# Attention maxima moved behind the next scores, with the order written down as strings

**Trace summary.** One profiled execution on the slowest core, in us unless ns is written; L12 is line 12 of the kernel. 1 busy time (PEld: TensorE's weight loads), 2 busy tenths in 40 slices (PEclk: granted clock), 3 DMA queues, 4 the chain that ended last, 5 costly groups with the idle time before them and its releaser, 6 DMA issues.

```text
span 974.1 us, 15892 instructions
## 1 busy us (share of the span) xinstructions
PE 918.0 (94%) x6214; PEld 392.7 (40%) x6214; DVE 614.4 (63%) x993; ACT 479.1 (49%) x656; POOL 280.4 (29%) x382
## 2 busy tenths in 40 slices
PE   4999999999989998889999898999999998999998
PEld 3556545444425444224534222243432221445444
DVE  7993446657777787777787767668775650252231
ACT  3651441243174331876332598843229999632340
POOL 4766361342044320123330011124101001252240
PEclk9999999999999999999999999999989999999999
DMA  7000140060000500000140000000000000000000
GB/s 267 1 1 1 44 65 1 2 109 1 1 2 2 102 8 1 2 1 2 44 66 1 23 2 2 1 1 1 1 22 2 1 2 1 2 1 1 22 1 22
DMA packets 19770, 20.22 MB, mean 21 GB/s; under 512 B 3057, under 2 KB 18417, under 8 KB 19697
## 3 DMA queue, kind: packets, MB, share of 16 engines
q1 hardware_dynamic: 18048, 17.76, 8.3%
q10 hardware_dynamic: 1648, 1.44, 0.5%
HBM read 12.78 MB, written 6.29 MB: 20 GB/s over the span
## 4 chain that ended last, share of the span: by engine, by line
PE 80%; ACT 7%; DVE 7%; issue 5%; DMA 0%; ACTq 0%; POOL 0%; DVEq 0%; POOLq 0%
PE ps L1159 13%; PE ps L1161 12%; PE ps L1160 12%; PE ps L1188 11%; PE ps L1354 9%; PE ps L1307 7%; PE ps L1189 5%; ACT inter L791 5%; PE ps L1335 5%; DVE sg L1099 2%; DVE sg L1096 2%; PE ps L1146 1%; PE ps L1262 1%; PE ps L1270 1%; PE ps L1278 1%
## 5 line engine op out<-in xcount | busy, mean ns | idle before, releaser
L791 ACT ACTIVATE inter<-ps 128x1024 f32<-128x1024 f32 (+3 forms) x320 | 266.3, 898 | 136.4 <-PE ps L1335 134.9
L1099 DVE TENSOR_REDUCE sg<-ps 128x2 f32<-128x1024 f32 (+3 forms) x222 | 226.8, 1042 | 51.1 <-PE ps L1307 31.6
L801 ACT ACTIVATE wreg<-ps,gelu_in 128x512 f32<-128x512 f32 x112 | 77.1, 688 | 259.1 <-PE ps L1161 259.1
L682 POOL TENSOR_TENSOR inter<-wreg,inter 128x512 f16<-128x512 f32 x112 | 129.3, 1157 | 233.5 <-ACT inter L771 233.4
L968 DVE SCALAR_TENSOR_TENSOR wreg<-ps,kappa,wreg 128x512 f32<-128x512 f32 x128 | 95.7, 747 | 132.8 <-PE ps L1161 129.2
L1188 PE MATMUL ps<-wd,inter 128*128 128x512 f16 x512 | 171.0, 380 | 0.0
L1354 PE MATMUL ps<-inter,v 128*17 128x512 f32 (+3 forms) x1280 | 151.9, 546 | 6.3 <-issue 4.0
L675 POOL TENSOR_SCALAR_AFFINE_SELECT inter<-inter 128x256 f32<-128x256 f32 x128 | 51.4, 408 | 362.3 <-ACT inter L791 360.9
L1096 DVE TENSOR_REDUCE sg<-ps 128x1 f32<-128x512 f32 (+3 forms) x196 | 114.1, 627 | 54.5 <-PE ps L1307 37.3
L1189 PE MATMUL ps<-wd,inter 128*128 128x256 f16 x512 | 139.6, 273 | 0.0
L1307 PE MATMUL ps<-kreg,qreg 48*128 48x512 f16 (+3 forms) x640 | 109.3, 354 | 19.3 <-DVE sg L1099 7.7
(11 more groups left out here) (131 smaller groups left out, 845.5 us busy)
## 6 DMA issues: line engine op xcount, KB each, us to landing
qk_split<-oT SPq DMA_DIRECT2D x4, 1024.0 KB, 4.1
kreg<-qk_split SPq DMA_DIRECT2D x24, 128.0 KB, 4.4
qreg<-qk_split SPq DMA_DIRECT2D x24, 128.0 KB, 7.1
out_x<-xres SPq DMA_DIRECT2D x4, 512.0 KB, 3.0
xres<-in_L_attn_x SPq DMA_DIRECT2D x3, 512.0 KB, 8.8
kreg<-in_L_ffn_gate_W_packed SPq DMA_DIRECT2D x4, 256.0 KB, 6.3
kreg<-in_L_ffn_up_W_packed ACTq DMA_DIRECT2D x4, 256.0 KB, 7.3
kreg<-in_L_ffn_down_W_packed SPq DMA_DIRECT2D x1, 1024.0 KB, 10.1
```

The source lines that it names most:

```text
L682: pool.tensor_tensor(inter[:, 1, u, :], prod_ring[:, u % 3, :], inter[:, 0, u, :], ALU.subtract).then_inc(s_inter, 1)
L791: act.activation(p_slot(pair)[:, :, 0:w // P, :], ps[:, 512 * b:512 * b + 1024].rearrange("p (a k q) -> p a k q", a=2, q=P)[:, :, 0:w // P ...
L1099: dve.tensor_reduce(m_part[:, r, part, col:col + 9:8], both[:, :, 0:width], AX.X, ALU.max).then_inc(s_slot_read, 1)
```

**Old kernel.**

- median of 3 runs: 975.6 us (974.34 to 976.14)
- profiled execution: 975.82 us, span 974.1 us
- TensorE (PE) busy: 918.0 us, 94% of the span
- VectorE (DVE) busy: 614.4 us, 63%
- ScalarE (ACT) busy: 479.1 us, 49%
- scores, L1335: 110.6 us in 640 matmuls
- maxima, L1307: 109.3 us in 640 matmuls
- weighted values, L1354: 151.9 us in 1280 matmuls
- exponentials, L791: 266.3 us in 320 instructions

**Computes.**

```python
x = x + 0.5 * ffn(layernorm(x))          # gate, up, gelu, down; hidden width 2048, 4-bit weights
x = x + attention(layernorm(x))          # 16 heads of 16, causal softmax over 2048 keys
x = x + 0.5 * ffn(layernorm(x))
```

**Patch.** The order is no longer computed. A string of letters for each entry of `MAIN` names the items in turn (s scores, p weighted values, m the next of maxima, negate and rows, c attention's output chain, f feed-forward, n statistics, t transpose, q and v projections), and the banks are dealt out as before. In attention, no max unit stands right behind weighted values any more: 54 units go behind the scores that follow. Letters m behind p that are left stand for negate and rows. The numbers of items, their shapes and the engines' code are the same.

```diff
+        PLAN = (
...
+            "mmpssmsspsmspsmspmmsspmmsspsmspsmmspsmmspsmspsmmspsmspsmmspsmspsmp",
...
+            ("mpssmsmspsmspsmspsmspmmsspsspsmmspsmmspsmspsmmmspsmspsmspsmspsmmspsmspsmmspsmspsmspsmspsmmsp"
+             "smspsmspsmspmmsspmmsmspsmspsmmspsmspsmspsmp"),
...
         def the_order():
...
-            def attention(c):
-                nonlocal pe, act, solo, ring
...
-                        scores()
-                        if hp == 0 and pv_next < t - 1:
-                            pv()
-                        credit = fill_attention(bank_end[pair_bank[pairs] if pairs < len(pair_bank) else 0],
-                                                credit + pace(n, (t, hp)))
...
+            queues = {"s": iter(scores), "p": iter(values), "m": iter(maxima), "c": iter(chain),
...
+            for (stretch, k), plan in zip(MAIN, PLAN):
+                turn, ring = 0, 0
...
+                for letter in plan:
+                    kind, n, u = next(queues[letter])
+                    at = None
+                    if kind in SLOTTED and stretch == "ffn":
+                        at, turn = ((4, 5), (6, 7))[turn], 1 - turn
+                    elif kind in SLOTTED:
+                        at = tuple(5 + (ring + a) % 3 for a in range(2 if kind == "max" else 1))
+                        ring += len(at)
+                    order.append((kind, n, u, at))
             return order
```

More of the change, by code:

```diff
@@ L221, in max_units @@
                     for q in range(TPC) for part in range(c + 1) for hp in range(2)]
+        PLAN = (
+            "fnfffffftfffqqfvfffnffffffffffffmmfmmfmmffmmfmftfmffmfmmfmfmmfmfmmfffmmfmmfmfmmfmfmm",
+            ("fnffmfmfmfmmftffmfqqfvmfmfmmfnffmfffffffffmmfmfmfmfmfmmfmfmtfmfmfmmffmmfmffmmfsmfmfsmmfsmfmf"
+             "mmfmf"),
+            "mmpssmsspsmspsmspmmsspmmsspsmspsmmspsmmspsmspsmmspsmspsmmspsmspsmp",
+            ("fpnfccffcfcfccfcfcfcfccfcftfmfqqnfvfmmfffmmfmfmfmmfmfmfmmfmfmfmmffmfmfmmtffmfmmffmmffmmfmfsm"
+             "fmmfsmfmmfsmfmfmmf"),
+            ("mpssmsmspsmspsmspsmspmmsspsspsmmspsmmspsmspsmmmspsmspsmspsmspsmmspsmspsmmspsmspsmspsmspsmmsp"
+             "smspsmspsmspmmsspmmsmspsmspsmmspsmspsmspsmp"),
+            ("fpnfccffcfcfccfcfcfcfccfcftfmfqqnfvfmfmfmmfmfmfmfmmffmfmfmfmfmmfmffmmfmtfmfmfmfmmfmfmfmmfmfm"
+             "fsmmfsmfmmfsmfmfmmf"),
+            ("pssmsmmspsspmmsspsmmspsmspsmspsmspsmspsmmspsmspsmspsmspsmspsmspsmmspsmspsmspsmspsmspsmspsmsp"
+             "smspsmmspsmspsmspsmspsmmspsmspsmmspsspmmsspsmmspsmspsmspsmmspsmspsmspsmspsmmspsmspsmspsmspsm"
+             "spsmspsmspsmp"),
+            ("fpmmfcfcfcfcfcfcfccffccfcfcmfmfmmnfffmfmfmffmfmfmfmmfffmmfmfmfmfmfmtfmfmmfmmffmmffmmfmfmfsmm"
+             "fsmfmfsmfmmfmf"),
+            ("mpssmsmspsmspsmspsmspsmmspsspsmmspsmspsmspsmspsmspsmspsspsmspsmspsmspsmspsmspsmspsmspsmspsms"
+             "psmspsmspsmspsmspsmspsmspsspsspsmspsmspsmspsmspsmspsmspsmspsmspsmspsmspsmmspsspsmspsspsspssp"
+             "sspsspsspsspsspsspsspsspsspsspsspsspsspsspsspsp"),
+            "fpfccffccffccfcfcfcfccfcfffnfffffffffffffffffftffffffffffffffff",
+            "ffffffffffffffffffffffffffffffffffffffffffffffff",
+        )
@@ L223, in the_order @@
         def the_order():
             order = []
[L229 to L237, removed]
-            for n in range(NGRP):
-                todo += [("max", n, u) for u in max_units(n // NG, n % NG)] + [("negate", n, None), ("rows", n, None)]
@@ L240, in the_order @@
[L240 to L341, removed]
-                            pv()
[L343 to L366, removed]
-                        if lead and pairs < lead and max(bank_end[0], bank_end[1], end.get(("in", steps[pairs // 2][0]), 1e9)) <= pe - 0.3 \
-                                and m >= 2:
-                            scores()
-                        fill_ffn()
@@ L372, in scores @@
-            def scores():
-                nonlocal act, pairs
-                t, hp = pairs // 2, pairs % 2
-                _, c, _, j = steps[t]
-                w, b = CT - max(0, P * (j - TPC * c)), pair_bank[pairs]
-                run("rows", 0.03 + w / 2400, max(bank_end[b], bank_end[b + 1]))
-                act = bank_end[b] = bank_end[b + 1] = max(act, pe + LAG) + 0.18 + 2 * w / 1207
-                exp_end.append(act + 0.55 * (j >= TPC * c))
-                order.append(("scores", t, hp, None))
-                pairs += 1
@@ L383, in pv @@
-            def pv():
-                nonlocal pe, act, pv_next, pv_in_bank
-                n, c, g, j = steps[pv_next]
-                w, last = CT - max(0, P * (j - TPC * c)), j == TPC * (c + 1) - 1
-                ready = max(exp_end[2 * pv_next + 1], max(pv_in_bank, bank_end[4]) if j == 0 else 0.0)
-                run("columns", 0.03 + 4 * w / 2400, ready)
-                order.append(("pv", pv_next, last, None))
-                if last:
-                    act = end["copy", n] = pv_in_bank = max(act, pe + LAG) + 0.62
-                pv_next += 1
@@ L394, in pace @@
-            def pace(now, place_now):
-                rest, due, room = 0, 0.0, 0
-                left = {}
-                for kind, n, _ in todo:
-                    left[n] = left.get(n, 0) + (kind == "max")
-                for n in range(now + 1, NGRP):
-                    rest += left.get(n, 0)
-                    pairs = 2 * (first_step[n] - place_now[0]) - place_now[1] - 1
-                    guests = sum(FFN_UNITS for k, (kind, c) in enumerate(MAIN)
-                                 if kind == "ffn" and MAIN.index(("attention", now // NG)) < k <
-                                 MAIN.index(("attention", n // NG)))
-                    due = max(due, rest / max(1, pairs + guests))
-                return due
@@ L409, in fill_attention @@
-            def fill_attention(until, credit):
-                while todo:
-                    item = todo[-1]
-                    start, late = start_of(item), 0.9 if credit >= 1 else 0.0
-                    if item[0] == "negate" or start <= pe + max(0.05, late) and \
-                            max(start, pe) + cost_of(item) <= until + late:
-                        credit -= item[0] == "max"
-                        put(todo.pop())
-                    else:
-                        break
-                return credit
@@ L421, in attention @@
-            def attention(c):
-                nonlocal pe, act, solo, ring
-                solo, ring = False, 0
-                credit = 0.0
-                for n in range(NG * c, NG * c + NG):
-                    while ("in", n) not in end:
-                        put(todo.pop())
-                    if pairs == 2 * first_step[n]:
-                        pe = max(pe, end["in", n])
-                    last_step = first_step[n] + TPC * (c + 1)
-                    while pairs < 2 * last_step:
-                        t, hp = pairs // 2, pairs % 2
-                        if pairs == first_pairs[c] + EARLY:
-                            pv()
-                        scores()
-                        if hp == 0 and pv_next < t - 1:
-                            pv()
-                        credit = fill_attention(bank_end[pair_bank[pairs] if pairs < len(pair_bank) else 0],
-                                                credit + pace(n, (t, hp)))
-                while pv_next < last_step - 1:
-                    pv()
-                for kind, q in (("o", 0), ("o", 1), ("split", 0), ("o", 2), ("split", 1), ("project", 0), ("o", 3),
-                                ("split", 2), ("project", 1), ("split", 3), ("project", 2), ("project", 3)):
-                    chain.append((kind, TPC * c + q, None))
-                chain.reverse()
@@ L447, in the_order @@
-            for kind, k in MAIN:
-                (ffn if kind == "ffn" else attention)(k)
+            scores, values, maxima, chain = [], [], [], []
+            for t in range(len(steps)):
+                scores += [("scores", t, 0), ("scores", t, 1)]
+                values.append(("pv", t, steps[t][3] == TPC * (steps[t][1] + 1) - 1))
+            for n in range(NGRP):
+                maxima += [("max", n, u) for u in max_units(n // NG, n % NG)] + [("negate", n, None), ("rows", n, None)]
@@ new lines, in the_order @@
+            for c in range(NCH):
+                chain += [(kind, TPC * c + q, None) for kind, q in
+                          (("o", 0), ("o", 1), ("split", 0), ("o", 2), ("split", 1), ("project", 0), ("o", 3),
+                           ("split", 2), ("project", 1), ("split", 3), ("project", 2), ("project", 3))]
+            jobs = range(2, len(JOBS))
+            queues = {"s": iter(scores), "p": iter(values), "m": iter(maxima), "c": iter(chain),
+                      "n": iter([("statistics", k, None) for k in jobs]), "t": iter([("transpose", k, None) for k in jobs]),
+                      "q": iter([("qk", c, a) for c in range(NCH) for a in range(2)]),
+                      "v": iter([("v", c, None) for c in range(NCH)])}
```

(7 more changed lines are left out.)

**Outcome.** Change in run time: -0.43%.

With the change the kernel took 970.57 us (median of 7, 968.99 to 972.12), and the kernel before, run beside it, 974.34 us: a ratio of 0.9957 with a 95% interval of 0.9942 to 0.9973, about 4.2 us less.

The account below looks back on a forecast made before the run. TensorE and ScalarE were taken to run almost neck and neck in attention. Gains of 1.2, about as much again, 0.6 and 0.1 us made 3.1 us at most, cut to 2.3 us: 973.3 us, range 970.3 to 976.6 us.

Parts of the forecast that it names:

- scores ahead of a unit start up to 0.23 us earlier: Second attention piece, around 410 us: scores put ahead of the maxima unit start up to 0.23 us earlier (410.75 - 410.52).
- the moved units gain 2.3 us in sum: All four attention pieces: earlier scores gain 3.1 us at most, 2.3 us after losses where TensorE's own work is the limit.
- its first term, 1.2 us: 30 us of the second piece: half of some ten units behind weighted values gain about 0.25 us each, 1.2 us.
- TensorE's waits for VectorE's wide reductions could be filled by the scores: 30 us of the second piece: TensorE waited 2.9 us for wide reductions, which the scores could now fill.
- The way to the other side: Moved units wait for unfreed banks, delaying following scores: 0.1 us for each of 54, 5.4 us, 981.0 us; slower chance 0.12.

**Why the prediction got the direction right and the cause wrong.**

**The main cause.** The gain comes from the PSUM banks of four units of maxima at the heads of the first, second and fourth attention pieces, not from the 54 moved units. Cutting the order into strings put these four letters into the attention strings, and so into banks 5 to 7 instead of 4 to 7. With these banks alone (the later units of the same pieces shift with them) and no unit moved, the kernel took 968.61 us against 974.61 us (ratio 0.9933); with the 54 moves alone and the four units in their old banks it took 977.24 us (ratio 1.0016). With the later units' banks shifted but the four units in the old banks it took the time of before (0.9995), which leaves the four units themselves; their new banks without the shift of the units behind them were not run.

How it works is seen at the head of the fourth piece. Timeline of the kernel before (L1307 the unit, L1099 its reduction on VectorE, L1354 the first weighted values, which write bank 4):

```profile
721.59 0.39 PE L1307 MATMUL ps<-kreg,qreg 48*128 48x512 f16 x2
...
722.61 1.22 DVE L1099 TENSOR_REDUCE sg<-ps 128x2 f32<-128x1024 f32 x1
...
723.93 1.71 PE L1354 MATMUL ps<-inter,v 128*17 128x512 f32 x8 [1.95 <-issue]
725.58 1.03 PE L1335 MATMUL ps<-qreg,kreg 50*128 50x512 f16 x4
```

and of the kernel after (L1139, L928, L1186):

```profile
718.94 0.39 PE L1139 MATMUL ps<-kreg,qreg 48*128 48x512 f16 x2
...
719.26 1.05 PE L1186 MATMUL ps<-inter,v 128*17 128x512 f32 x8
...
719.97 2.47 DVE L928 TENSOR_REDUCE sg<-ps 128x1 f32<-128x512 f32 x4
```

Before, the unit lay in banks 4 and 5, and TensorE stood still until VectorE had first finished the residual of the feed-forward piece and then read the unit: from unit to weighted values 2.34 us. After, 0.32 us: 2.02 us saved. At the head of the second piece the way from the units ahead of the head unit to the weighted values went from 4.40 us (382.34 to 386.74) to 2.91 us (381.47 to 384.38). At the first piece nothing was gained (265.20 and 265.21): there two units stand at the head, and the second now waits 1.24 us for a bank itself. With the fourth piece's head alone in the new bank the kernel took 972.84 us against 974.61 us (ratio 0.9975, 2.4 us).

**The rest of the size is, by an estimate, clock.** 1.5 and 2.0 us of waiting are 3.5 of the 6.5 us that the new banks are worth (0.0067 of 974.6). Behind the wait at the fourth piece the granted clock fell to 0.50, 1.2 GHz. Stretches of the kernel before: length, busy time of PE, PEld, DVE, ACT, POOL, granted clock, DMA share and GB/s:

```profile
720.00:722.00 2.00, 1.98 (x12) 0.80 (x10) 1.70 (x3) 0.00 (x0) 0.00 (x0) 1.00 0.00 0
722.00:724.00 2.00, 0.07 (x4) 0.10 (x8) 1.79 (x3) 0.00 (x0) 0.00 (x0) 1.00 0.16 56
724.00:726.00 2.00, 2.00 (x12) 0.21 (x13) 0.00 (x0) 0.00 (x0) 0.00 (x0) 0.55 0.62 206
726.00:728.00 2.00, 1.73 (x10) 0.34 (x6) 0.92 (x2) 1.77 (x2) 0.00 (x0) 0.50 0.00 0
728.00:730.00 2.00, 2.00 (x12) 0.26 (x10) 1.66 (x3) 2.00 (x3) 0.00 (x0) 0.50 0.00 0
730.00:732.00 2.00, 2.00 (x15) 0.36 (x14) 0.55 (x1) 0.77 (x1) 0.00 (x0) 0.75 0.00 0
```

TensorE was busy for 0.07 of 2.00 us, and then worked at half clock, where the weighted values took 1.71 us instead of 1.05. Over 23 executions of the kernel before the mean granted clock was 0.9937; five at 0.991 took 976.70 us in the mean, six at 0.996 took 973.49 us, which is 0.64 us for each 0.001. With the new banks alone it was 0.9980 in all five executions. By that rate the 0.0043 between them are worth an estimated 2.8 us, and 3.5 and 2.8 come to 6.3 of the 6.5 us. The share of the clock is worked out so and not isolated by a run.

The head of the fourth piece gave little of it. With the new banks at that head alone, the mean granted clock over 12 executions was 0.9941, hardly above 0.9937: by the same rate an estimated 0.3 us, which with 2.0 us of waiting makes 2.3 of the 2.4 us. In the trace of the kernel before the clock fell at two more places, about 15 us behind the heads of the first and of the second piece (one stretch of each, columns as above):

```profile
280.00:282.00 2.00, 2.00 (x12) 0.28 (x12) 1.62 (x2) 1.08 (x2) 0.81 (x2) 0.61 0.00 0
...
404.00:406.00 2.00, 2.00 (x14) 0.28 (x6) 0.84 (x2) 0.35 (x2) 0.00 (x0) 0.50 0.00 0
```

In the trace of the changed kernel both stretches are at 1.00. So, by these means, most of the clock's share came with the new banks at the first and second pieces; how these brought it about is not shown. The Trainium skill, "TensorE: Matmul & The Clock Gate", Part 1, says that activity releases the throttle, and that how many matmuls run throttled varies from run to run. The trace agrees on both: behind the gap at the fourth piece the clock fell, it rose again (0.75 from 730 us, 1.00 from 732 us) while TensorE was busy, and executions of one kernel had means from 0.991 to 0.996.

**Step by step.**

- *That scores ahead of a unit start up to 0.23 us earlier.* Right: in one pair of the second piece they start 0.23 us ahead of the unit, and ScalarE idles 0.28 us instead of 0.56.
- *That the moved units gain 2.3 us in sum.* Wrong in sign, and this is the step that failed. The moves alone made the kernel slower, 977.24 us against 974.61 us (ratio 1.0016, about 1.6 us). I summed the earlier scores and left out of the sum what the later units wait for. The idle time behind its first term, 1.2 us, was not the order's doing alone either: ScalarE idled 5.6 us in 30 us of the second piece of the kernel before, 6 of which (402 to 408 us) ran at a mean granted clock of 0.72. With the new banks and no unit moved it idled 3.9 us there, at a clock of 1.00, and with the moves on top 4.4 us.
- *That TensorE's waits for VectorE's wide reductions could be filled by the scores.* Wrong in sum. With the moves put on top of the new banks, these waits grew from 16.8 to 19.0 us in the first three pieces, most in the third (5.9 to 7.1 us), where 26 units moved; with the moves alone, against the kernel before, from 15.0 to 17.2 us. The 2.2 us agree with what the moves cost: on top of the new banks 2.3 us (ratio 0.9957 with them, 0.9933 without), alone about 1.6 us.
- *The way to the other side: a moved unit meets a bank that VectorE has not freed.* The mechanism fits, the size does not: I gave it 0.1 us for each of 54 units, 5.4 us; the net cost is 1.6 to 2.3 us, some 0.03 to 0.04 us for each.
- *What was not in the sum at all:* the wait ahead of weighted values. The page before had it: 6.3 us of idle time in front of that group, 4.0 of them put down to "issue", that is, to no wait that the profile shows. I took the change of notation for neutral and read no bank of any unit at the seam between two strings.

So the forecast of 973.3 us had the right side by luck, for a wrong reason: a gain of 2.3 us where the moves lost about 2 us, and a gain of 6.5 us that it did not know of.

**What to carry to other kernels.**

When an order is rewritten in another notation, compare more than the order: which buffer each item gets is part of the program, and it changes at the seams, where one stretch's rule hands over to the next. A scratch unit placed last before a stage should not use the buffer that the stage writes first. And an item moved off one engine's path moves onto another's: add the waits of the item that goes later to the gain of the one that goes earlier.

**What the runs showed of the hardware.**

The same wait was not followed by the same clock. With the moves alone, TensorE was again held up for 1.95 us at the head of the fourth piece, and in that execution the granted clock stayed at 1.00 (stretches, columns as above):

```profile
726.00:728.00 2.00, 0.46 (x8) 0.16 (x8) 1.44 (x2) 0.00 (x0) 0.00 (x0) 1.00 0.36 123
728.00:730.00 2.00, 1.35 (x14) 0.21 (x6) 0.61 (x2) 1.05 (x2) 0.00 (x0) 1.00 0.42 139
```

So one trace's fall of the clock must not be put down to one wait as a fixed price; the mean clock over many executions is the firmer number. Also, the profile put the wait at the fourth piece down to "issue", though in each trace that shows it the weighted values start 0.10 us after the reduction's end (723.83 to 723.93 in the kernel before).
